# Layers two and three of a graph network: a ring of five gather buffers, x loaded item by item, and a PSUM operand in the one-hot comparison

## What was changed

The buffers of gathered rows become a ring of `len(fetched)`: five in layers two and three, two in layer one as before. `x_own` is no longer loaded whole by ScalarE's queue early in layer two; SyncE loads the two tiles of each item into a ring of four in layer three. The ramp that `pick` compares with is copied once into a PSUM bank as fp32, and `pick` reads it there in these two layers. For that bank the transpose result moves to the free quarter of the bank of the hidden layers.

```diff
 def gather_rows(pool, XP, src_at, rows, used, fetched, before, ahead=None):
+    ring = len(fetched)
     for b in range(BLKS):
         ...
-        if before + b >= 2:
-            pool.wait_ge(used, before + b - 1)
+        if before + b >= ring:
+            pool.wait_ge(used, before + b - ring + 1)
         for e in range(2 * GB):
             ...
-            pool.indirect_dma_start(rows[:, b % 2, e, :], ...).then_inc(fetched[b % 2], 16)
+            pool.indirect_dma_start(rows[:, b % ring, e, :], ...).then_inc(fetched[b % ring], 16)

 def later_layers(...):
-        rows = sb("rows", [P, 2, 2 * GB, 3 * C], BF16)
+        rows = sb("rows", [P, PARTS, 2 * GB, 3 * C], BF16)          # PARTS is 5
-        x_own = sb("x_own", [P, J, C])
+        x_own = sb("x_own", [P, RN, 2, C])                          # RN is 4
-        tp, yp = turned_ps[:, 0:P], y_ps[:, 0:P]
+        tp, yp = hidden_ps[:, 3 * P:4 * P], y_ps[:, 0:P]
     # ScalarE, set_up
-                act.dma_start(x_own[:, 0:J - 1, :], x[0:(J - 1) * P, :]...).then_inc(loaded, 16)
-                act.dma_start(x_own[0:N_LAST, J - 1, :], x[(J - 1) * P:N, :]).then_inc(loaded, 16)
     # SyncE
+            def bring_x(it):
+                if from_item(it, RN):
+                    sp.wait_ge(sems["normed"], it.n - RN + 1)
+                    sp.sem_inc(storing, 1)
+                ...
+                    sp.dma_start(x_own[:, it.slot, :, :], x[bass.ds(it.at * P, 2 * P), :]...).then_inc(x_in[it.slot], 16)
             def step(h):
                 load(h, 1)
+                for it in items(h):
+                    bring_x(it)
     # DVE
+            ramp = ramp_ps[:, 0:2 * P].rearrange("p (n i) -> p n i", i=2)
+            dve.tensor_copy(ramp, values[:, 0:P, :]).then_inc(ramped, 1)
+            dve.wait_ge(ramped, 1)
-                    pick(dve, h.back(1), sel, values, near_at, used, sel_ready, 0)
+                    pick(dve, h.back(1), sel, ramp, near_at, used, sel_ready, 0)
     # in norm, layer three
-                oi.link(dve.tensor_tensor(own, own, x_own[:, bass.ds(it.at, 2), :], ALU.add))
+                dve.wait_ge(x_in[it.slot], 16 * (it.turn + ...))
+                oi.link(dve.tensor_tensor(own, own, x_own[:, it.slot, :, :], ALU.add))
     # in nodes, layer three
-                    pick(dve, h, sel, values, near_at, used, sel_ready, BLKS)
+                    pick(dve, h, sel, ramp, near_at, used, sel_ready, BLKS)
```

More of the change, by code:

```diff
@@ L853, in gather_rows @@
             ahead(b)
-        if before + b >= 2:
-            pool.wait_ge(used, before + b - 1)
+        if before + b >= ring:
+            pool.wait_ge(used, before + b - ring + 1)
         for e in range(2 * GB):
             i, at = (m * 2 * GB + e) // GC, (m * 2 * GB + e) % GC
-            pool.indirect_dma_start(rows[:, b % 2, e, :], None, XP.rearrange("p (j c) -> (p j) c", c=3 * C),
+            pool.indirect_dma_start(rows[:, b % ring, e, :], None, XP.rearrange("p (j c) -> (p j) c", c=3 * C),
                                     bass.IndirectOffsetOnAxis(ap=src_at[:, 2 * k + i, at:at + 1], axis=0))\
-                .then_inc(fetched[b % 2], 16)
+                .then_inc(fetched[b % ring], 16)
 def first_layer(nc, SRC2, A, XP, XP2, parts, rcnt, cnt, ident, src_at, near_at, slot_at, picked, values, win):
@@ L1109, in edge_sums @@
 def edge_sums(pe, b, sel, rows, edge_acc, sel_ready, fetched, edge_made, used, layer):
-    m = b.place % PARTS
-    pe.wait_ge(fetched[b.b2], 16 * 2 * GB * (layer * BLKS // 2 + b.turn2 + 1))
+    m, ring = b.place % PARTS, len(fetched)
+    pe.wait_ge(fetched[b.place % ring], 16 * 2 * GB * (layer * BLKS // ring + (b.turn2 if ring == 2 else b.fifth) + 1))
     pe.wait_ge(sel_ready, layer * BLKS + b.c + 1)
@@ L1117, in edge_sums @@
         i, at = (m * 2 * GB + e) // GC, (m * 2 * GB + e) % GC
-        mm = pe.matmul(edge_acc[:, i * 3 * C:(i + 1) * 3 * C], sel[:, b.b2, e // 2, :, e % 2], rows[:, b.b2, e, :],
+        mm = pe.matmul(edge_acc[:, i * 3 * C:(i + 1) * 3 * C], sel[:, b.b2, e // 2, :, e % 2], rows[:, b.place % ring, e, :],
                        start=(at == 0), stop=(at == GC - 1))
@@ L1186, in later_layers @@
         acc = [ctx.enter_context(nc.psum_tensor(f"two_acc{i}", [P, 512], F32)) for i in range(2)]
-        edge_acc, turned_ps, y_ps, hidden_ps = (
-            ctx.enter_context(nc.psum_tensor(f"two_{n}", [P, 512], F32)) for n in ("edge_acc", "turned", "y", "hidden"))
+        edge_acc, ramp_ps, y_ps, hidden_ps = (
+            ctx.enter_context(nc.psum_tensor(f"two_{n}", [P, 512], F32)) for n in ("edge_acc", "ramp", "y", "hidden"))
         flux_ps = [ctx.enter_context(nc.psum_tensor(f"two_flux{i}", [P, 2, 2 * P], F32))[:, 0, :].rearrange("p (j c) -> p j c", j=2)
                    for i in range(2)]
-        tp, yp = turned_ps[:, 0:P], y_ps[:, 0:P]
+        tp, yp = hidden_ps[:, 3 * P:4 * P], y_ps[:, 0:P]
         hp = [hidden_ps[:, i * P:(i + 1) * P] for i in range(3)]
-        brought, fetched = ([sem(f"{n}{b}") for b in range(2)] for n in ("brought", "fetched"))
+        brought, fetched = ([sem(f"{n}{b}") for b in range(m)] for n, m in (("brought", 2), ("fetched", PARTS)))
         issued, summed, order, made, storing = (sem(n) for n in ("issued", "summed", "order", "made", "storing"))
         sel_ready, used, edge_made, tabled = (sem(n) for n in ("sel_ready", "used", "edge_made", "tabled"))
-        edge_order, item_order = sem("edge_order"), sem("item_order")
+        edge_order, item_order, ramped = sem("edge_order"), sem("item_order"), sem("ramped")
         cleared, loaded, setup = sem("cleared"), sem("loaded"), sem("setup")
@@ L1200, in later_layers @@
         row_stored = [sem(f"row_stored{b}") for b in range(RN)]
-        n_loaded = 16 * (2 * 8 + 5 + 2)
+        x_in = [sem(f"x_in{b}") for b in range(RN)]
+        n_loaded = 16 * (2 * 8 + 5)
         block = ctx.enter_context(nc.Block())
@@ L1212, in set_up @@
             def set_up():
-                act.wait_ge(cleared, 4)
+                act.wait_ge(cleared, 3)
                 for half in range(2):
@@ L1223, in set_up @@
                     act.dma_start(t[:, :], a.partition_broadcast(P)).then_inc(loaded, 16)
-                act.dma_start(x_own[:, 0:J - 1, :], x[0:(J - 1) * P, :].rearrange("(j p) c -> p j c", p=P)).then_inc(loaded, 16)
-                act.dma_start(x_own[0:N_LAST, J - 1, :], x[(J - 1) * P:N, :]).then_inc(loaded, 16)
             def step(h):
@@ L1276, in load @@
                 sp.dma_start(win[:, b, :, :, :].rearrange("p h j n -> p (h j n)"), A[bass.ds(pair_of(h, layer) * P, P), :]).then_inc(brought[b], 16)
+            def bring_x(it):
+                if from_item(it, RN):
+                    sp.wait_ge(sems["normed"], it.n - RN + 1)
+                    sp.sem_inc(storing, 1)
+                if isinstance(it.n, int) and it.n == PAIRS - 1:
+                    sp.dma_start(x_own[:, it.slot, 0, :], x[(J - 2) * P:(J - 1) * P, :]).then_inc(x_in[it.slot], 16)
+                    sp.dma_start(x_own[0:N_LAST, it.slot, 1, :], x[(J - 1) * P:N, :]).then_inc(x_in[it.slot], 16)
+                else:
+                    sp.dma_start(x_own[:, it.slot, :, :], x[bass.ds(it.at * P, 2 * P), :].rearrange("(j p) c -> p j c", p=P))\
+                        .then_inc(x_in[it.slot], 16)
             def store(it):
@@ L1296, in step @@
                         store(it)
-            chunks(sp, step, DP, 2 * PARTS)
+            chunks(sp, step, DP - 1, 2 * PARTS)
+            step(Chunk(0, DP - 1, 2 * PARTS))
             for c in range(EARLY):
@@ L1382, in _ @@
             dve.memset(WY[:, :], 0.0).then_inc(cleared, 1)
-            dve.memset(x_own[:, J - 1, :], 0.0).then_inc(cleared, 1)
             dve.memset(WO[:, :, :], 0.0).then_inc(cleared, 1)
@@ L1482, in norm @@
                 oi.link(dve.tensor_tensor(own, xw[:, :, :], scale_of(it.at), ALU.mult))
-                oi.link(dve.tensor_tensor(own, own, x_own[:, bass.ds(it.at, 2), :], ALU.add))
+                dve.wait_ge(x_in[it.slot], 16 * (it.turn + (2 if isinstance(it.n, int) and it.n == PAIRS - 1 else 1)))
+                oi.link(dve.tensor_tensor(own, own, x_own[:, it.slot, :, :], ALU.add))
                 def root():
```

## The computation

```python
def _lightgcn_layer(x, src, dst, num_nodes):          # 12500 nodes, 64 channels, 412500 edges sorted by dst
    msgs = x[src]
    summed = segment_sum(msgs, dst, num_segments=num_nodes)
    counts = segment_sum(ones(src.shape[0]), dst, num_segments=num_nodes)
    return summed / maximum(counts, 1.0)[:, None]

y = x
for _ in range(3):                                     # layers one, two and three
    y = _lightgcn_layer(y, src, dst, 12500)
x1 = _layernorm(x + y)
# then, for each edge: MLPs of x1[src] and x1[dst], joined into a flux, summed over dst, added, normed
```

## Where the time went without the edit

| | before |
|---|---|
| median of 3 runs (lowest, highest) | 7178.82 us (7177.23, 7182.2) |
| the profiled execution's own time, and its span | 7176.26 us, 7174.6 us |
| PE busy over the span | 5422.5 us (76%) |
| GpSimd (POOL) busy | 5199.4 us (72%) |
| DVE busy | 4797.9 us (67%) |
| ACT busy | 2617.7 us (36%) |
| dense matmuls of layers two and three, L1359 | 16072, 1388.4 us busy |
| their edge gathers, L858 | 1120, 1078.5 us busy, mean 963 ns |
| gathers of the edge pass, L1903 | 3224, 3065.4 us busy, mean 951 ns |

### One profiled run, no edit

The page is one execution under the profiler, slowest core; times in us unless marked ns, Lnnn a source line. Parts: engine busy times, 40 slices in busy tenths (PEclk is TensorE's granted clock), DMA queues, the critical chain, the costliest instruction groups (busy, mean ns, idle before and its releaser), DMA issues.

```text
span 7174.6 us, 162682 instructions
## 1 busy us (share of the span) xinstructions
PE 5422.5 (76%) x49929; PEld 4403.3 (61%) x50131; DVE 4797.9 (67%) x9655; ACT 2617.7 (36%) x5446; POOL 5199.4 (72%) x5066
## 2 busy tenths in 40 slices
PE   2699999999999999956666666666666666666665
PEld 1699999999999999934444444444444444444443
DVE  6899898932222555566777777777777777777776
ACT  0588888820000111123333333333333333333333
POOL 4588887847776766567777777777777777777775
PEclk6799999999999999978888888888888888888888
DMA  5343333356665766656666666666666666666664
GB/s 158 120 138 138 138 137 136 139 180 231 218 224 210 239 229 232 211 149 162 166 166 165 165 169 166 166 166 168 166 165 166 168 166 166 165 165 168 166 166 124
DMA packets 597746, 1226.27 MB, mean 171 GB/s; under 512 B 328415, under 2 KB 405995, under 8 KB 580217
## 3 DMA queue, kind: packets, MB, share of 16 engines
q0 software_dynamic: 212704, 619.72, 33.8%
q1 hardware_dynamic: 368954, 570.16, 23.3%
q10 hardware_dynamic: 15471, 29.03, 1.3%
HBM read 1020.69 MB, written 197.70 MB: 170 GB/s over the span
## 4 chain that ended last, share of the span: by engine, by line
POOL 30%; issue 14%; PE 7%; DMA 4%; ACT 2%; POOLq 0%; ACTq 0%; DVE 0%; SPq 0%; DVEq 0%
POOL edge_rows L1903 30%; DMA edge_rows<-node_table,edge_et 4%; PE edge_mp L1931 3%; PE edge_zp L1942 1%; PE edge_tp L1920 1%; PE edge_tp L1923 1%; PE edge_sums_ps L1957 1%; ACT edge_h L2006 1%; ACT edge_sq L2013 1%; ACT edge_rows L1999 0%; DMA node_sums<-edge_seg 0%; PE edge_zp L1939 0%; POOLq L1900 0%; POOLq L140 0%; DMA edge_end_sums<-node_sums 0%
## 5 line engine op out<-in xcount | busy, mean ns | idle before, releaser
L1903 POOL DMA_INDIRECT edge_rows<-node_table,edge_et x3224 | 3065.4, 951 | 982.5 <-issue 943.8
L1920 PE MATMUL edge_tp<-ident,edge_yc 128*128 128x128 f32 x1612 | 524.6, 346 | 1399.9 <-ACT edge_h L2006 1359.6
L858 POOL DMA_INDIRECT two_rows<-x_parts,src_at x1120 | 1078.5, 963 | 502.7 <-issue 358.8
L1359 PE MATMUL two_acc<-x_parts,win 128*128 128x192 bf16 x16072 | 1388.4, 247 | 19.2 <-issue 13.1
L1359 PEld LDWEIGHTS two_acc<-x_parts,win 128*128 128x128 fp8e4 x16072 | 1344.6, 98 | 31.0 <-issue 20.3
L1998 ACT ACTIVATE edge_yc<-edge_rows 128x512 f32<-128x512 f32 x403 | 253.7, 630 | 2638.7 <-DMA edge_rows<-node_table,edge_et 2606.6
L1920 PEld LDWEIGHTS edge_tp<-ident,edge_yc 128*128 128x128 f32 x1612 | 277.0, 172 | 1490.6 <-issue 1303.2
L1931 PE MATMUL edge_mp<-edge_h,edge_W 128*128 128x512 f32 x1612 | 1184.9, 877 | 8.9 <-ACT edge_h L2006 8.9
L1090 ACT ACTIVATE win<-one_count 128x784 fp8e4<-128x784 f32 x1312 | 1069.2, 825 | 147.7 <-PE one_count L1041 85.5
L858 POOL DMA_INDIRECT one_rows<-x_parts,src_at x560 | 861.7, 1539 | 185.7 <-issue 169.5
L2138 DVE TENSOR_REDUCE edge_ssq<-edge_sq 128x8 f32<-128x512 f32 x403 | 276.3, 686 | 980.5 <-ACT edge_sq L2013 978.5
(11 more groups left out here) (334 smaller groups left out, 7393.4 us busy)
## 6 DMA issues: line engine op xcount, KB each, us to landing
win<-adjacency SPq DMA_DIRECT2D x80, 3136.0 KB
adjacency<-win SPq DMA_DIRECT2D x41, 3136.0 KB
edge_near<-near_ids SPq DMA_DIRECT2D x403, 192.0 KB
edge_rows<-node_table,edge_et POOLq DMA_INDIRECT x3224
two_rows<-x_parts,src_at POOLq DMA_INDIRECT x1120
node_table<-two_row SPq DMA_DIRECT2D x49, 322.0 KB
edge_own<-node_table SPq DMA_DIRECT2D x46, 322.0 KB
node_sums<-edge_seg SPq DMA_DIRECT2D x806, 16.2 KB
```

The lines of the kernel that those rows point to most:

```text
L858: pool.indirect_dma_start(rows[:, b % 2, e, :], None, XP.rearrange("p (j c) -> (p j) c", c=3 * C), bass.IndirectOffsetOnAxis(ap=src_at[:, ...
L1359: mm = pe.matmul(acc[b][:, half * 3 * C:(half + 1) * 3 * C], win[:, b, half, j, :].bitcast(FP8), now[:, j, :], start=(j == 0), stop=(j == ...
L1903: pool.indirect_dma_start(rows[:, h.b, t, :], None, T5, bass.IndirectOffsetOnAxis(ap=et[:, h.b, 0, t:t + 1].bitcast(I32), axis=0))\
L1920: pe.matmul(to, yc[:, h.b % 2, 2 * pr:2 * pr + 2, :].rearrange("p t c -> p (t c)"), ident[:, :], is_transpose=True, start=True, stop=False)
```

## Timing with the edit

Run time stayed within half a per cent, down by 0.17%.

| | before | after |
|---|---|---|
| median of 38 runs (lowest, highest) | 7177.86 us (7168.9, 7188.87) | 7165.93 us (7159.7, 7172.37) |
| ratio, 95% interval | | 0.9983 [0.9978, 0.9988] |
| the profiled execution's span | 7174.6 us | 7158.0 us |
| layer two: its first dense matmul to the first of layer three | 740.5 us | 728.4 us |
| layer three: from there to the last item's transpose | 813.4 us | 810.3 us |

The change makes the kernel 0.17% faster, 12 us of the medians; the interval of the ratio lies clear of 1. The profiled execution of the changed kernel is the lowest of its runs, so the two spans lie 16.6 us apart; the lengths of the layers are read within one execution each.

What follows compares the result with a forecast made beforehand. It took GpSimd's gathers to bound layer two: 28 us over 40 blocks, counted as 18 after TensorE's pace and the first blocks' lead, plus 2 for x's load, none from the ring: 20 us faster, 7159 us, range 7144 to 7175.

Steps and rivals of the forecast that it cites:

- Layer two is bound by the gathers: Layer two: GpSimd sets the pace, 1.288 us a gather, 18.0 us a block of 14, against 17.2 us for TensorE's step.
- A ring of five does nothing for a producer that never waits for a buffer: Layer two's gathers: GpSimd never waits for a free buffer, so five row buffers gain nothing; 0 us of the sum.
- The comparison with both inputs in SBUF holds a gather up: Layer two: the gather beside the comparison takes 1.64 us, against 0.94; the PSUM operand saves 0.7 us a block, 28 us.
- The block of gathers would take 17.4 us: Layer two: a block takes about 0.7 us less than 18.0 us, so 17.4 us, if the comparison leaves GpSimd alone.
- TensorE's own pace caps the gain: Layer two: TensorE's step of 17.2 us limits the gain to about 0.7 us a step.
- the first blocks' lead: Layer two: takes some of the 28 us, leaving 18 us counted; no size of its own given.
- 2 us for the load of x: Layer two: the single load of x, which costs TensorE 2.5 us, goes; 2 us gained.
- Layer three and the longer comparison: Layer three: more buffers change no end; the comparison grows 0.8 us from 1.09 us, but DVE mostly waits for TensorE.
- The strongest way to slower: Layer three: longer comparison on the path in all 41 steps, 33 us lost against 20 gained, 7192 us; slower: chance 0.07.

## Afterwards

### Why the prediction was right in direction and range, and where its steps failed

It forecast 7159 us (7144 to 7175), 20 us faster; measured were 7165.93 us, 12 us faster. The size fell short: it gave 0.70 to a gain of over 0.2% and 0.23 to a change within 0.2%, and the measured 0.17% lies in the second. The main cause is the one it named for where the time goes: in layer two GpSimd's gathers are slower than TensorE's steps and set the end of the layer, 719.2 us of gathers and 740.5 us of layer. The change takes 20.4 us from GpSimd (698.8 us), and layer two follows by 12.1 us (728.4 us), until TensorE's pace, with the stalls that no gather causes, is the limit. Two independent parts shorten the gathers, and each alone brings the layer almost to that limit: with the PSUM operand alone 728.6 us and 11.3 us less time, with the old operand and the ring of five (and x by item, which gains nothing) 730.8 us and 9.6 us less.

**Layer two is bound by the gathers: right.** With the ramp in SBUF, layer two took GpSimd's time plus 20 to 22 us in all seven kernels: 719.2 and 740.5 us before, 710.5 and 730.8 with the ring of five, 709.6 and 729.5 with that ring but no further run ahead than with two buffers, 712.1 and 731.9 with two buffers and five semaphores, 728.1 and 750.0 with five buffers and two semaphores, 724.5 and 744.5 with x by item alone, and 741.3 and 761.0 with an fp32 ramp in SBUF, where comparisons hold the gathers up longer. With 698.8 us of gathers it took 728.4 us, 29.6 us more: there the rule ends.

**"A ring of five does nothing for a producer that never waits for a buffer": this step failed.** As a statement on buffers it held: five buffers with two semaphores gained nothing (4.6 us above the kernel before), and two buffers with five semaphores gained 9.8 us. But the ring also changes the semaphores that the gathers signal from two to five, and that removes gaps which the prediction had counted as pace. It took GpSimd's 1.288 us a gather, the mean of 300 us, as what a gather needs. The timeline shows 1.25 us in most cycles and, with two semaphores, one gap of 2 to 3 us in each 112 gathers, 9 us over layer two. That the sum put nothing down for the ring came out right beside the PSUM operand, for a reason it did not have: with that operand two buffers and two semaphores took 7165.11 us and the whole change 7165.93 us, as TensorE is the limit there.

**The comparison with both inputs in SBUF holds a gather up: right as a mechanism, wrong in size.** The prediction put 0.7 us on each of the 40 blocks, 28 us. Its evidence that a PSUM operand leaves GpSimd alone was a gather of 0.94 us beside a DVE operation that reads PSUM, but that gather started 0.16 us ahead of the operation, and such a gather is not held with SBUF operands either. The changed kernel shows it: a gather that starts 0.02 us into the comparison takes 0.94 us, and no gather of layer two takes over 1.1 us. A gather is held only where it starts while the comparison runs. The comparison took 1.09 us and a gather starts each 1.25 us, and only 16 of 40 blocks of layer two had a gather of over 1.1 us. GpSimd's busy time fell by 11.2 us (540.2 to 529.0), 0.28 us a block. The timeline of the kernel before shows a block that goes free: the gather starts 0.03 us ahead of the comparison and the next one after its end.

```profile
1850.12 0.94 POOL L858 DMA_INDIRECT two_rows<-x_parts,src_at  x1 [0.30 <-issue]
1850.15 1.09 DVE L1105 TENSOR_TENSOR two_sel<-values,near_at 128x1792 bf16<-128x1792 bf16 x1 [0.25 <-DVE x_parts L1391]
1851.37 0.94 POOL L858 DMA_INDIRECT two_rows<-x_parts,src_at  x1 [0.30 <-issue]
```

With the ramp as fp32 in SBUF the comparison took 2.02 us, longer than the 1.25 us between two gathers; 39 of 40 blocks had a held gather, of up to 2.58 us, and the kernel took 28 us more than before. The Trainium skill, "SBUF — State Buffer", section "Who interferes with whom", says that a DVE instruction with two SBUF inputs contends with a GpSimd instruction that reads SBUF, and that one with a single SBUF input outside the two-port modes does not. The traces agree on both: gathers that start during the former take up to 1.83 us in the kernel before and up to 2.58 us with the fp32 ramp in SBUF, and at most 1.05 us beside the latter.

**The block of gathers would take 17.4 us: right by number, by luck.** It took 17.47 us (698.8 over 40). In place of 0.7 us, 0.51 us went from a start of 17.98 us: 0.28 us from the operand and 0.23 us from the long gaps (9.2 us over 40), which the prediction did not know. Its 18.0 less 0.7 is 17.3, not 17.4.

**TensorE's own pace caps the gain: right, with the cap too far off.** The prediction set a step at 17.2 us, from a stretch without a stall, so that the cap of 0.7 us a step, 28 us over 40, took nothing from the 28 us of the operand. It went down to 18 us for the first blocks' lead, for which it had no row. The 8,596 matmuls at 82.1 ns are 706 us, but layer two took 728.4 us though no matmul waited for rows. TensorE stalls about every ten steps for DVE or for its next instruction, 2.8 to 3.2 us each, 12.0 us in the layer with the one at its end, and the matmuls behind such a stall run slower: the granted clock, 1.00 (2.4 GHz) in the stretches between, averages 0.91 over the 20 us around a stall and 0.83 over the 20 us around the layer's end, so a part of them is at the lower level of 1.2 GHz, and 98 matmuls take 9.9 us for 8.25. One such place after the change, in the timeline and in the busy times by window (PE, PEld, DVE, ACT, POOL, clock, DMA, GB/s):

```profile
1863.61 8.25 PE L1374 MATMUL two_acc<-x_parts,win 128*128 128x192 bf16 x98
1875.06 9.90 PE L1374 MATMUL two_acc<-x_parts,win 128*128 128x192 bf16 x98 [3.20 <-DVEq L1409]
```

```profile
1865.00:1885.00 20.00, 16.80 (x185) 16.41 (x183) 5.77 (x15) 0.00 (x0) 15.12 (x17) 0.91 0.63 218
```

An average step is 17.8 us, where a clean one takes 17.33. The layer's 41 steps of 17.8 us are its 728.4 us, 12.1 us below the 740.5 before, where the prediction counted 18 us: TensorE's pace is the term that was mis-sized.

**2 us for the load of x: wrong.** The wait of 2.5 us beside the load did go. But with x by item, the operand in SBUF, two buffers and two semaphores the kernel took 7180.52 us against 7175.81 us, ratio 1.0008 [0.9999, 1.0017], and with the PSUM operand layer two took 728.6 us with x at once and 728.4 us in the whole change. A single wait of TensorE isn't a gain while the last gather sets the end of the layer.

**Layer three and the longer comparison: right.** The comparison grew by 0.93 us (0.8 forecast) and DVE's busy time by 75 us; layer three took 810.3 us for 813.4, a gain that no run ties to a part of the change. The strongest way to slower, 33 us in layer three, didn't come.

### What to carry to other kernels

Where one engine's instruction runs beside another's and slows it, count how often they meet, from the starts in the timeline and the two periods, before a cost seen once is multiplied by every pass. A mean pace hides rare long gaps; list the gaps of the engine that sets the pace before taking its mean as what it needs. And the limit that the next engine puts on a gain is its pace with its own stalls, which a long stretch shows and a clean one doesn't.

A change that makes more buffers also makes more semaphores here, and it was the second that paid: with the ramp in SBUF, two buffers with five semaphores took 7164.78 us for 7174.59 us, with no SBUF spent on more buffers. With the ramp in PSUM it paid nothing more, as TensorE had become the limit.

### What the runs showed of the hardware that was not expected

With two semaphores for the gathers, GpSimd stands still for 2 to 3 us, at times 7 to 8, before one gather in 112, from the second gather of the ninth block on; with five semaphores it never does, in layer two or in layer three. With two semaphores layer three shows such gaps too, again 112 gathers apart, three of 4.1 to 5.2 us and a last one of 1.4 to 2.9 us. Two semaphores alone don't make them: layer one's gathers signal two in every kernel, take 1.54 us in the mean, and show no gap at these places. The gap stays at the same gather whether x is loaded at once or by item, whether there are two or five buffers, and whether the operand is in PSUM; it isn't a wait for TensorE, since the kernel with five semaphores and the same wait has none. What GpSimd waits for in it was not settled: the values of the semaphores, the number of gathers in flight on one semaphore and the state of the queue were not told apart.

A gather is held by a DVE comparison of two SBUF operands only if it starts while that runs; it then ends 0.82 us after it, whatever the operands' types (1.09 us in 2-byte form, 2.02 us with one fp32 operand; 1868.51 and 1869.32 us in the kernel before, 1732.84 and 1733.67 us with the fp32 ramp). A comparison that starts behind the gather's own start, be it by 0.03 us, costs it nothing: in the seven kernels with the ramp in SBUF, 438 gathers of layers two and three ran into a comparison that way, and none took over 1.06 us.
